# Layer 1's expert routing taken apart: pieces beside the head attention, row counts with a scan, and a fourth of the rows settled in two more steps

**Profile.** How to read it: one execution, slowest core, us unless ns; L and a number is a source line. 1 busy time by engine, 2 the same in 40 slices (tenths; PEclk the granted TensorE clock), 3 DMA queues, 4 the chain that set the end, 5 groups by cost and what they waited for, 6 DMA issues and landing times. The chain is left out here.

```text
span 1530.5 us, 28809 instructions
## 1 busy us (share of the span) xinstructions
PE 1075.3 (70%) x8707; PEld 821.8 (54%) x8708; DVE 852.2 (56%) x2106; ACT 665.5 (43%) x2340; POOL 701.1 (46%) x837
## 2 busy tenths in 40 slices
PE   4786788875299999946888847887643013999870
PEld 1454566652288888844666525565532012887750
DVE  1543666645155555524888545666674673556663
ACT  1221677730144545523666606764430313555440
POOL 1776455524588100023766433452574734006675
PEclk9899999965599999976999977999675555999985
DMA  8224333201344111130000052654213735668764
GB/s 284 78 77 136 111 122 119 69 1 55 117 118 148 51 55 41 42 116 14 29 27 14 1 105 53 106 109 67 67 54 107 231 102 169 191 188 247 232 191 123
DMA packets 129949, 159.45 MB, mean 104 GB/s; under 512 B 13840, under 2 KB 106318, under 8 KB 129856
## 3 DMA queue, kind: packets, MB, share of 16 engines
q1 hardware_dynamic: 115008, 119.68, 27.6%
q0 software_dynamic: 14848, 38.59, 8.2%
HBM read 88.72 MB, written 72.88 MB: 106 GB/s over the span
## 5 line engine op out<-in xcount | busy, mean ns | idle before, releaser
L2241 POOL DMA_INDIRECT se_got<-back,m_place x96 | 97.5, 1016 | 133.1 <-DMA back<-se_yr 96.7
L1139 ACT ACTIVATE ha_p<-ha_sc,ha_nm 128x128 f32<-128x128 f32 x256 | 91.3, 396 | 89.8 <-DVE ha_nm L990 54.4
L949 POOL TENSOR_TENSOR ha_p<-ha_p,ha_rz 128x512 f32<-128x512 f32 x64 | 66.3, 1056 | 115.3 <-DVE ha_rz L994 115.3
L1751 DVE TENSOR_TENSOR gb_hb<-gb_ph,sp_b 128x512 f32<-128x512 f32 x92 | 63.6, 692 | 95.7 <-PE gb_ph L1835 93.6
L445 POOL DMA_INDIRECT sa_got<-back_rows,place x32 | 32.8, 1024 | 179.3 <-POOLq L32 170.5
L608 ACT ACTIVATE sa_p<-sa_sc,sa_nm 128x128 f32<-128x128 f32 x256 | 90.8, 389 | 34.4 <-DVE sa_nm L489 32.1
L608 ACT ACTIVATE xa_p<-xa_sc,xa_nm 128x128 f32<-128x128 f32 x256 | 90.8, 390 | 27.0 <-PE xa_tp L693 15.5
L1835 PE MATMUL gb_ph<-gb_xh,sp_wh 128*128 128x256 bf16 x368 | 101.5, 276 | 0.7 <-issue 0.7
L1835 PE MATMUL gb_ph<-gb_xl,sp_wh 128*128 128x256 bf16 x368 | 101.5, 276 | 0.0
L1835 PE MATMUL gb_ph<-gb_xh,sp_wl 128*128 128x256 bf16 x368 | 101.5, 276 | 0.0
L436 POOL TENSOR_TENSOR xa_p<-xa_p,xa_rz 128x512 f32<-128x512 f32 x64 | 65.0, 1042 | 66.6 <-DVE xa_rz L493 66.6
(11 more groups left out here) (479 smaller groups left out, 3350.0 us busy)
## 6 DMA issues: line engine op xcount, KB each, us to landing
sent<-sp_zero SPq DMA_DIRECT2D x8, 2048.0 KB, 7.9
se_xr<-sent SPq DMA_DIRECT2D x64, 256.0 KB, 3.1
back<-se_yr SPq DMA_DIRECT2D x64, 256.0 KB, 4.3
rt_stage<-in_L_ffn_w SPq DMA_DIRECT2D x32, 384.0 KB, 4.1
sp_stage<-in_L_ffn_w SPq DMA_DIRECT2D x32, 256.0 KB, 2.7
sp_stage<-in_L_ffn_w POOLq DMA_DIRECT2D x32, 256.0 KB
sent_rows<-sp_zero SPq DMA_DIRECT2D x1, 5888.0 KB, 19.2
gb_xr<-sent_rows SPq DMA_DIRECT2D x23, 256.0 KB, 2.8
```

What stands on the lines that cost most here:

```text
L949: pool.tensor_tensor(p[:, b], p[:, b], rz[:, b, :].unsqueeze(2).to_broadcast([P, 4, P]), ALU.mult).then_inc(S["scaled"], 1)
L1139: op = act.activation(p[:, b, j, :], sc[b][:, j, :], ACT.Exp, bias=nm[:, b, j:j + 1], accum_out=z[:, b, j:j + 1])
L1751: dve.tensor_tensor(hb[:, u % 2], ph[u % 4][:], b1, ALU.add).then_inc(S["biased"], 1)
L2241: pool.indirect_dma_start(out=got[:, t, c, :], out_offset=None, in_=M["back"][0:2 * done[k] * P, :], in_offset=bass.IndirectOffsetOnAxis(a ...
```

**Old kernel.**

| what | value |
|---|---|
| time, median of 3 runs | 1539.01 us (1538.97 to 1539.16) |
| profiled execution, its own time | 1532.38 us |
| its span | 1530.5 us |
| granted TensorE clock over the span | 0.849 |
| stretch 880 to 1145 us (head attention) | DVE busy 161.45 us, PE 180.95, ACT 128.01, POOL 118.43 |
| stretch 1164 to 1284.5 us (dispatch) | POOL busy 71.13 us, DVE 77.87, ACT 29.36, PE 12.50 |
| stretch 1284.5 to 1530.5 us (experts) | PE busy 185.65 us, DVE 135.68, ACT 107.10, POOL 102.71 |
| POOL L949 (head attention's scaling) | idle before it 115.3 us, ended by DVE ha_rz L994 |

**Task.**

```python
score = einsum('bsid,bsjd->bsij', Q, K) / sqrt(HEAD_DIM)     # heads attend to heads
attn = einsum('bsij,bsjd->bsid', softmax(score), V)
...
x = layernorm(x).reshape(-1, 256)                            # 2048 rows
scores = softmax(x @ classifier_weight.T)                    # 40 experts, 8 of them pass x through
_, topk_idx = top_k(scores + e_score_correction_bias, 6)
topk_w = take_along_axis(scores, topk_idx) * 2.5
out = x * zero_w                                             # the weight of the 8
for e in range(32):                                          # silu(x Wg) * (x Wu) Wd, by w[:, e]
    ...
```

**Modification.** In head attention the routing of groups 0 and 1 is cut into pieces: some stand on VectorE between the maxima and the inverses of a step (`beside_exponentials`), some behind a step. Group 2's statistics, logits and choice follow behind the last step, ahead of the last projection, and so do group 1's places. A running sum over experts is one scan, and block counts are rounded row counts. Block owners are worked out once, all shares (`pw`) late in `dispatch`. GpSimd sends 27 of the 96 scatters in head attention (32 before), and 69 in `dispatch` (64 before). Group 2 gets its places in two rounds. Five weight buffers are loaded ahead in head attention; `dispatch` had three, loaded there. The pair behind which a tile's sums stand in VectorE's program comes from a small schedule (`back_at`).

Lines that were taken out of the routing functions are left out here; they stand in the kernel above.

```diff
+        TURNS, LOGITS, COUNTS = {7: 0, 12: 1}, {8: 0, 13: 1}, {10: 0, 15: 1}
...
+            if n in TURNS:
+                USES += [("r", TURNS[n], 0), ("r", TURNS[n], 1)]
+            if n in LOGITS:
+                USES.append(("l", LOGITS[n], 0))
+            if n in COUNTS:
+                USES.append(("c", COUNTS[n], 0))
+        USES += [("r", 2, 0), ("r", 2, 1), ("l", 2, 0)]
...
-        SHARES = {12: 0, 15: 1}
-        SENDS = {11: (0, range(0, 5)), 12: (0, range(5, 11)), 13: (0, range(11, 17)), 14: (0, range(17, TG * TOP1)),
-                 15: (1, range(SENT_IN_HEADS))}
...
+                if g == NG - 1:
+                    for e in range(NSTAGE):
+                        sp.dma_start(M["stage"][:, e, :], w_dram[e]).then_inc(M["w_in"][e], 16)
...
+                if n == 6:
+                    norm_pool(pool, MS, RB[0], K, 0)
+                if n == 11:
+                    norm_pool(pool, MS, RB[1], K, 1)
                 if n + 1 < NN:
                     scale(n + 1, 1)
-                if n in SENDS:
-                    k, picks = SENDS[n]
-                    pool.wait_ge(MS["placed"], k + 1)
-                    route_send(pool, M, k, RB[k]["xn"], picks)
+                if 12 <= n < 15:
+                    pool.wait_ge(MS["placed"], 1)
+                    route_send(pool, M, 0, RB[0]["xn"], range(3 * (n - 12), 3 * (n - 11)))
+            norm_pool(pool, MS, RB[2], K, 2)
+            route_send(pool, M, 0, RB[0]["xn"], picks_of(0)[9:])
+            pool.wait_ge(MS["placed"], 2)
+            route_send(pool, M, 1, RB[1]["xn"], picks_of(1)[:SENT_IN_HEADS])
+            pool.wait_ge(M["scattered"][0], 16 * len(picks_of(0)))
...
+            def beside_exponentials(n):
+                if n == 6:
+                    norm_stats(dve, MS, RB[0], xs, 0)
+                if n == 9:
+                    route_softmax(dve, M, L, R, 0)
+                if n == 10:
+                    route_choose(dve, M, L)
+                if n == 11:
+                    route_ends(dve, M, L, 0)
+                if n == 12:
+                    route_places(dve, M, L, 0)
+                    norm_apply(dve, MS, RB[1], xs, 1)
+                if n == 13:
+                    route_zero(dve, M, L, R, xs, RB[0]["xn"], 0)
+                if n == 14:
+                    route_softmax(dve, M, L, R, 1)
+                if n == 15:
+                    norm_stats(dve, MS, RB[2], xs, 2)
+
+            def behind_step(n):
+                if n == 6:
+                    norm_apply(dve, MS, RB[0], xs, 0)
+                if n in TURNS:
+                    taken(("r", TURNS[n], 1))
+                if n in LOGITS:
+                    taken(("l", LOGITS[n], 0))
+                if n in COUNTS:
+                    taken(("c", COUNTS[n], 0))
+                    wait_emptied(dve, ("c", COUNTS[n], 0))
+                if n == 10:
+                    route_weights(dve, M, L, 0)
+                    norm_stats(dve, MS, RB[1], xs, 1)
+                if n == 11:
+                    route_keys(dve, M, L, 0)
+                if n == 14:
+                    route_choose(dve, M, L)
+                    route_weights(dve, M, L, 1)
...
+            norm_apply(dve, MS, RB[2], xs, 2)
+            route_round(dve, M, L, 1)
+            taken(("r", 2, 1))
+            taken(("l", 2, 0))
+            route_softmax(dve, M, L, R, 2)
+            route_choose(dve, M, L)
+            route_weights(dve, M, L, 2)
...
+            taken(("r", 2, 0))
+            routed(2)
...
+def route_zero(dve, M, L, R, xs, xn, g):
+
+    link(dve, M, dve.tensor_reduce(L["zs"][:], tiles_of(M["wt"], g)[:, :, NR1:], AX.X, ALU.add))
+    link(dve, M, dve.tensor_scalar(L["zs2"][:], L["zs"][:], R["scale"], None, ALU.mult))
+    for t in range(TG):
+        x = xs[:, g * TG + t, :]
+        op = dve.scalar_tensor_tensor(out=x, in0=xn[:, t, :], scalar=L["zs2"][:, t:t + 1], in1=x, op0=ALU.mult, op1=ALU.add)
+    link(dve, M, op)
 
 
 def route_ranks(dve, M, L, k, rank, tot):
 
     _, a, b = ROUNDS[k]
...
+    old, now = k % 2, 1 - k % 2
+    link(dve, M, dve.tensor_tensor(L["u"][:], M["cnt"][:, old], M["cap"][:, old], ALU.subtract))
+    link(dve, M, dve.tensor_tensor(M["cnt"][:, now], M["cnt"][:, old], tot, ALU.add))
+    return dve.tensor_tensor(L["r"][:, a:b], rank[:, a:b], over_tiles(L["u"][:], b - a), ALU.add)
+
+
+def route_ends(dve, M, L, k):
+
+    old, now = k % 2, 1 - k % 2
+    cnt, end = M["cnt"][:, now], M["ends"][:, k + 1]
+    link(dve, M, dve.tensor_scalar(L["round"][:], cnt, P / 2 - 0.5, P * 2.0 ** 23, ALU.add, ALU.add))
+    link(dve, M, dve.tensor_scalar(M["cap"][:, now], L["round"][:], P * 2.0 ** 23, None, ALU.subtract))
+    link(dve, M, dve.tensor_tensor(L["new"][:], M["cap"][:, now], M["cap"][:, old], ALU.subtract))
+    link(dve, M, dve.tensor_tensor_scan(end, M["ones"][:], L["new"][:], M["ends"][:, k, NR1 - 1:NR1], ALU.mult, ALU.add))
+    link(dve, M, dve.scalar_tensor_tensor(out=L["base"][:], in0=end, scalar=1.0, in1=L["new"][:], op0=ALU.add, op1=ALU.subtract))
+    link(dve, M, dve.scalar_tensor_tensor(out=L["d"][:], in0=M["after"][:], scalar=1.0, in1=L["base"][:], op0=ALU.add, op1=ALU.subtract))
+
+
+def route_keys(dve, M, L, k):
+
+    g, a, b = ROUNDS[k]
+    s, n = slice(a, b), b - a
+    r, k1, k2, k3 = (L[x][:, s] for x in ("r", "k1", "k2", "k3"))
+    link(dve, M, dve.scalar_tensor_tensor(out=k1, in0=r, scalar=0.0, in1=over_tiles(L["d"][:], n), op0=ALU.is_lt, op1=ALU.mult))
+    link(dve, M, dve.tensor_tensor(k2, k1, r, ALU.add))
+    link(dve, M, dve.tensor_tensor(k3, k2, over_tiles(L["base"][:], n), ALU.add))
+    link(dve, M, dve.tensor_tensor(tiles_of(M["key"], g)[:, s], k3, M["sel"][:, s], ALU.mult))
 
 
 def route_places(dve, M, L, k):
     g, a, b = ROUNDS[k]
...
+    s = slice(g * TG + a, g * TG + b)
+    for t in range(g * TG + a, g * TG + b):
+        op = dve.max(M["p8"][:, t, :], M["key"][:, t, :])
     link(dve, M, op)
...
+    link(dve, M, dve.tensor_scalar(L["miss"][:, a:b], M["p8"][:, s], 0.5, float(NB1 * P + 1), ALU.is_lt, ALU.mult))
+    dve.scalar_tensor_tensor(out=M["place"][:, s, :], in0=M["p8"][:, s], scalar=-1.0, in1=L["miss"][:, a:b], op0=ALU.add,
+                             op1=ALU.add).then_inc(M["s"]["placed"], 1)
+    link(dve, M, dve.scalar_tensor_tensor(out=L["grown"][:], in0=L["new"][:], scalar=0.0, in1=M["ends"][:, k + 1], op0=ALU.is_gt, op1=ALU.mult))
+    link(dve, M, dve.tensor_tensor(M["after"][:], M["after"][:], L["grown"][:], ALU.max))
...
+def route_shares(dve, M, g, eq, eq2, sums):
     over = [P, TG, TOP1, NR1]
...
+    link(dve, M, dve.tensor_tensor(eq[:], tiles_of(M["key"], g).unsqueeze(2).to_broadcast(over),
+                                   tiles_of(M["p8"], g)[:, :, 0:TOP1].unsqueeze(3).to_broadcast(over), ALU.is_equal))
+    link(dve, M, dve.tensor_tensor(eq2[:], eq[:], tiles_of(M["wt"], g)[:, :, 0:NR1].unsqueeze(2).to_broadcast(over), ALU.mult))
+    link(dve, M, dve.tensor_reduce(sums[:], eq2[:], AX.X, ALU.add))
+    link(dve, M, dve.tensor_scalar(tiles_of(M["pw"], g), sums[:], SCALE1, None, ALU.mult))
...
+            norm_pool(pool, MS, B, K, g)
+            route_send(pool, M, 1, M["xn"][1], picks_of(1)[SENT_IN_HEADS:])
+            for k in FIRST:
+                pool.wait_ge(MS["placed"], k + 1)
+                route_send(pool, M, k, M["xn"][g - 1], picks_of(k))
+            for k in LAST:
+                pool.wait_ge(MS["placed"], k + 1)
+                route_send(pool, M, k, B["xn"], picks_of(k))
+            for k in range(len(ROUNDS)):
+                pool.wait_ge(M["scattered"][k], 16 * len(picks_of(k)))
...
+            for k in FIRST:
+                dve.wait_ge(S["counted"], k - FIRST[0] + 1)
+                link(dve, M, route_ranks(dve, M, L, k, rank, tot[:]))
+                route_round(dve, M, L, k)
+                if k == FIRST[0]:
+                    norm_apply(dve, MS, B, xs, g)
+            low_weights(range(0, 4))
+            dve.wait_ge(S["logits"], 1)
+            route_shift(dve, M, L, lg[:]).then_inc(S["shifted"], 1)
+            route_softmax(dve, M, L, R, g)
+            route_choose(dve, M, L)
+            route_weights(dve, M, L, g)
+            for j, k in enumerate(LAST):
+                dve.wait_ge(S["counted"], k - FIRST[0] + 1)
+                link(dve, M, route_ranks(dve, M, L, k, rank, tot[:]))
+                route_round(dve, M, L, k)
+                low_weights(range(4 + 2 * j, 6 + 2 * j))
+            route_owners(dve, M, before, *owner_scratch)
+            for h in range(1, NG):
+                route_zero(dve, M, L, R, xs, M["xn"][h] if h < g else B["xn"], h)
+                low_weights(range(4 + 4 * h, 8 + 4 * h))
+            for h in range(NG):
+                route_shares(dve, M, h, eq, eq2, sums)
+                low_weights(range(20 + 3 * h, 23 + 3 * h))
...
+            high_weights(range(0, 2))
+            for half in range(2):
+                act.wait_ge(S["full"], half + 1)
```

(141 more changed lines are left out.)

207 lines of the change are left out of this document (49 added, 158 removed).

**After the run.** Faster: a run takes 2.8% less time than it did.

| | before | after |
|---|---|---|
| time, median | 1539.09 us (1538.97 to 1539.57, 4 runs) | 1497.01 us (1494.7 to 1498.16, 4 runs) |
| ratio, 95% interval | | 0.9724 (0.9707 to 0.9741) |
| profiled execution: its own time, its span | 1532.38, 1530.5 us | 1498.16, 1495.8 us |
| start of the span to dispatch's first GpSimd operation | 1166.22 us | 1150.44 us |
| from there to the first operation of the experts' stage | 118.4 us | 107.5 us |

The kernel is 42.1 us faster by the medians. The traces show 34.7 us of it: 15.8 up to dispatch, 10.9 in dispatch, 8.0 in the experts' stage. The other 7 us cannot be placed in a stage: the one profiled execution of before lay 6.7 us under its median, that of after 1.2 us above.

The account below looks back on a forecast made before the run. It took GpSimd to bound dispatch, VectorE to hold up head attention's scaling, and the chain behind the 49th gather the experts' stage. Dispatch -11, experts -8 and -1, head attention -6 and 0 sum to -26 us: 1513 us, between 1502 and 1524.

Parts of the forecast that it names:

- some 5 us of operations for each of two groups: Head attention: block count over 16 steps, doubling sums and settling leave VectorE for two groups, partly hidden; -6 us.
- pieces ahead of the inverses: Head attention: part of the strongest way to a slower kernel, delaying every step; 1554 us in all, chance of slower 0.03.
- The stretch behind the loop: Before the last projection: group 2's routing, an estimated 13 us, fills VectorE's idle 13.51 us; 0 us.
- GpSimd's idle 18.93 us: Dispatch: GpSimd's wait for the last group's places goes, since group 2 is chosen earlier; 18.93 us gained.
- five scatters more: Dispatch: five added GpSimd scatters at 1.35 us each cost 6.8 us.
- one normalisation less: Dispatch: one fewer normalisation gives 1.3 us back.
- the weights beside them: Dispatch: weight splitting beside all scatters slows some of them; 2 us allowed.
- the rounds: Experts' stage: with group 2 in two rounds, tiles 8 and 9 need only pair 46, so GpSimd goes on; -8 us.
- the places of the sums: Experts' stage: sums placed at their time spare VectorE, and TensorE behind it, some stalls; -1 us.

**Why the prediction was wrong.**

The forecast was 1513 us with a range of 1502 to 1524; measured were 1497.01 us. The direction held, the size did not: 42.1 us were gained where 26 were forecast.

**The main cause, and the step that failed.** The largest part of the gain is in the head attention, and it comes from where VectorE's routing stands in the program more than from how much of it there is. The loop over the 16 steps fell from 206.1 to 185.8 us. With the new, shorter arithmetic put back in lumps behind the steps it took 194.9 us; with the old operations added as dummies to the new pieces, 189.8 us; with both, 202.8 us. So placement is worth 9.1 us with the new arithmetic and 13.0 with the old, the work 4.0 us in pieces and 7.9 in lumps, and together they bring back 17.0 of the 20.3 us. The prediction said that some 5 us of operations for each of two groups go, partly hidden, and put 6 us down for it. That lies within what the work was worth. What failed is that the placement stood in its sum at nothing: it named pieces ahead of the inverses only as a danger, and never asked what the next step's engines wait for. Before, a lump of 9.15 us, group 0's placing and group 1's statistics, stood ahead of the maxima that ScalarE's exponentials need; ScalarE waited 8.65 us behind it and TensorE 8.14, against 3.96 and 2.70 us in the changed kernel. With the new arithmetic in lumps these waits came back, at 7.60 and 6.60 us. From 1004 us to the end of the loop ScalarE waited 36.1 us for the maxima before the change and 11.2 after it. The rest, 3.3 us, is likely group 1's placing, which left the loop; no run had it alone. That the loop is shorter because GpSimd issues fewer scatters in it (8 against 23) can hold for hardly more than these 3.3 us: with 14 in it the loop took 183.1 us.

**The stretch behind the loop.** Forecast as free, because group 2's routing fits the 13.51 us in which VectorE stood idle. It does fit, and yet the stretch grew by 5.2 us, from 26.8 to 32.0: the stage now waits for the landing of group 0's last scatter, which is issued behind the loop, and VectorE idles 7.46 us behind its last sum. With nine of these scatters moved up behind steps 12 to 14 that idle time was 0.99 us. The prediction had noted when GpSimd would have issued its scatters, not when they would have landed, though the trace of before showed 9.16 us from the last scatter's issue to the next stage. This term, put at nothing, failed too, and with the opposite sign: the loop gained 20.3 us where 6 were forecast, the stretch behind it lost 5.2 where 0 was, and 0.7 us came ahead of the loop.

**Dispatch.** Forecast -11 us, measured 118.4 to 107.5 us, -10.9. The sum was GpSimd's idle 18.93 us gone, five scatters more at 1.35 us, one normalisation less, 2 us for the weights beside them. Measured were 69 scatters without a gap at 1.42 us each. Before, the 64 took 1.36 us each, so the scatters slowed down by some 4 us and not by 2, and the stage closed 7.83 us after the last one and not 9.16; that the sum came out is in part luck, for these two misses nearly cancel. All this rests on the two traces; no run undid this part alone.

**The experts' stage.** Forecast -9 us, measured -8.0, but for a reason that was weighed wrongly. The prediction gave 8 us to the rounds (GpSimd's 8.38 us of idle time ahead of the 49th gather) and 1 us to the places of the sums. With group 2 in one round again the stage took 1.8 us longer, little more than one trace differs from another, and the kernel 1497.55 us, no different from 1497.01. With the old rule for the sums it took 4.2 us longer and the kernel 1502.62 us. Two parts of one chain overlap here: GpSimd waited for the 52nd pair's results, and these were late (166.4 us into the stage before, 159.0 after, 167.7 with the old rule for the sums) because VectorE had stalled on sums whose rows were not back. Either part alone removes most of that wait: it was 2.55 us with one round and the new rule, 0.30 us with two rounds and the old rule. Reading idle time as belonging to the nearest cause gave nearly the right sum with the wrong owner.

**What is left open.** The traces show 34.7 of the 42.1 us. The profiled execution of before was 6.7 us faster than the median of its kernel, so the difference is not in any stage that can be pointed at. It goes with the granted TensorE clock: of the fifteen later executions of before, the two at 0.839 took 1542.94 and 1546.83 us, the three at 0.849, the clock of the profiled one, 1534.3 to 1537.23 us. Against 34.7 us the forecast of 26 was short by 8.7: 9.8 from the head attention, -0.1 from dispatch and -1.0 from the experts' stage.

**What to carry to other kernels.**

Price side work in a software pipeline by the first operation behind it that another engine waits for: here 6.9 us of added operations cost the loop 7.9 us as part of lumps ahead of that one, while 7.7 us of the same operations cost 4.0 us where most of them stood in pieces ahead of something nobody waits for. Before giving an idle gap to the nearest change, ask what made its releaser late; it may be an engine that stalled one step earlier on a consumer that stood too early in program order. A transfer counts until it lands: work moved to a stage's end brings its landing time with it, here over 7 us.

**What the runs showed of the hardware.**

Some short VectorE operations took several times their length while GpSimd scaled the probabilities. The block counting of group 0, in the loop, and the same two operations of group 1 behind it, VectorE's timeline of the changed kernel:

```profile
1068.34 0.91 DVE L2020 TENSOR_TENSOR ha_route_new<-m_cap 128x32 f32<-128x32 f32 x1
1069.28 0.99 DVE L2021 TENSOR_TENSOR_SCAN m_ends<-m_ones,m_ends,ha_route_new 128x32 f32<-128x32 f32 x1
...
1124.73 0.19 DVE L2020 TENSOR_TENSOR ha_route_new<-m_cap 128x32 f32<-128x32 f32 x1
1124.95 0.28 DVE L2021 TENSOR_TENSOR_SCAN m_ends<-m_ones,m_ends,ha_route_new 128x32 f32<-128x32 f32 x1
```

GpSimd beside the first two:

```profile
1068.12 2.08 POOL L951 TENSOR_TENSOR ha_p<-ha_p,ha_rz 128x512 f32<-128x512 f32 x2 [6.99 <-DVE ha_rz L1000]
```

0.91 and 0.99 us against 0.19 and 0.28: the two end near 1069.25 and 1070.27 us, about where each of GpSimd's two scalings of 1.04 us ends. The Trainium skill, page "SBUF — State Buffer", section "Who interferes with whom", says that a VectorE instruction with two inputs in SBUF (the on-chip memory) contends with a GpSimd instruction that reads SBUF, and the same page's "Summary: rules for kernel authors" that the second to issue is blocked until the first finishes. By that rule the two operations were held, and the trace agrees, with the numbers above. It does not hold VectorE beside every GpSimd operation: at 1071.15 us a sum of two 128x128 inputs took its usual 0.29 us while GpSimd's 128x4 operation of 1070.44 us, 1.02 us long, was under way.

This is one reason why VectorE's busy time fell by only 4.4 us (91.69 to 87.33) though many operations had left the loop: with the same arithmetic in lumps behind the steps it was 82.85 us from 1000 us to the end of the loop. The pieces beside the exponentials are longer, but they are longer where nothing waits for them.

TensorE worked at half clock after such a stop. With the routing in lumps, its eight transposes ahead of the stop took 1.04 us at a granted clock of 1.00 (2.4 GHz); the eight behind it, after 6.60 us of idle time, took 1.94 us at 0.50 (1.2 GHz).
